# Relation stage of a graph kernel: one weighing an iteration, hots in three buffers, every eighth pair copied by VectorE

## The chip, the cores and the metric

One core of a Trainium2 chip. The metric is device microseconds of one execution; lower is better. A core has TensorE (PE; its weight loads are shown apart as PEld), VectorE (DVE), ScalarE (ACT), GpSimd (POOL) and SyncE (SP). Each runs its own list of instructions in order, and they wait for each other by semaphores.

## The reference

A graph network of 6250 nodes with 64 features and 200,000 edges, sorted by destination. A normalised layer with two graph convolutions comes first, then the relation layer, in which the change lies. With `h` the normalised features and 8 relation weights `W_r` (64x64):

```
deg = segment_sum(ones, dst)
hw  = einsum('nd,rdf->rnf', h, W)            # h W_r for each node and relation
M   = segment_sum(hw[etype, src] / deg[dst], dst)
x   = x + where(deg > 0, relu(0.2 * h + 0.8 * M), h)
```

## The kernel before, in words

`program` runs stages one after the other; `relate` (L1346) is the last but one. It computes `M` for two sets of destinations in one loop of 28 iterations (`z.ITERS`). About half of the destinations (3520) go by **gathered rows**: POOL gathers rows of the table `hw` from HBM by indirect DMA (L1463), 8 at a time in four slots, VectorE makes a one-hot matrix of their places in a window (L1506, "window hots"), and TensorE multiplies (L1609, `sum_group`); VectorE adds the window's sums to `sums` (L1514, `add_window`). The other destinations go by **dense adjacency**: 171 units of 16 destinations, 6 units an iteration, 3 ahead of the loop.

A unit is 8 *pairs* of destinations. For a pair, TensorE multiplies two one-hot matrices of its edges, `low` (the low part of the source) and `keys` (source block and relation), into one of two pair banks in PSUM (L1582, `build_pair`: two matmuls of 392 columns, one for each destination). That gives the counts of edges by source and relation. They are copied as fp16 to one of three unit buffers in SBUF (`evacuate`, L1395; ScalarE does it in `copy_pair`, L1398). Ten pairs later (`LAG`) TensorE uses the unit: `use_slice` (L1595) multiplies the 49 blocks of `h` (as two fp16 halves) with the counts of the unit, 6 or 7 blocks a step, and sums in one of two unit banks. So a *step* of TensorE's list is one pair, one slice, and after steps 2, 14, 26 and 38 of 48 a group of gathered rows.

The finished unit bank holds, for 16 destinations and 8 relations, the sum of `h` over the edges. VectorE scales it into `unit_sums` (`take_unit`, L1520). A *weighing* (`weigh`, L1620) multiplies it with the 8 matrices `W_r` and sums over relations: 8 fp32 matmuls of 64 weight columns, each in two records, moving every eighth fp32 of `unit_sums`. It takes 3 units, that is 48 columns, and runs after steps 14 and 38. ScalarE copies its result to `sums` (`place`, L1417).

Order and waits: VectorE makes the hots of 4 pairs as a *batch* (L1485 `low`, then four of L1488 `keys`), into one of two buffers; batch n waits until the pairs of batch n-2 are made. Pair n waits for its batch (`batch_made`) and, through `wait_copies` (L1569), until pair n-2 has been copied out of its bank (`by_act`). `VECTOR_EVERY = 0` keeps `by_vector` (L1336) false, so ScalarE copies all pairs, and waits for one semaphore, `pair_made`, or for the first pair of a unit for two (`unit_used`: the unit buffer is free).

Of the kernel before, what the change touches and what calls it, by code (L numbers as in the profile page):

```python
# [37 lines left out]
BANK = 512  # L38
# [5 lines left out]
PIECES = 3  # L44
# [4 lines left out]
UNIT = 16  # L49
UNITS = 6  # L50
# [1272 lines left out]
GROUP_STEPS = UNITS * UNIT_PAIRS // SLOTS  # L1323
WEIGH_UNITS = 3
VECTOR_EVERY = 0

# [9 lines left out]
def by_vector(n):  # L1336

    return VECTOR_EVERY > 0 and n % VECTOR_EVERY == VECTOR_EVERY - 1

# [6 lines left out]
def relate(nc, z, m, d, sem):  # L1346
# [16 lines left out]
    NEW = WEIGH_UNITS * UNIT  # L1363
    GROUPS = z.ALL_UNITS // WEIGH_UNITS
    PER = UNITS // WEIGH_UNITS
    DCOL = z.STEP * SLOTS * GATHERS * z.ITERS + 2 * P
    assert SLOTS * GATHERS * z.STEP == P and z.DENSE + P // 2 + span <= DCOL
    assert DCOL + UNIT * z.ALL_UNITS <= z.SEG * BANK and UNITS % 3 == 0 and UNITS % 2 == 0 and FIRST_UNITS == WEIGH_UNITS == 3
    assert FIRST % (2 * BATCH) == 0 and STEPS % (2 * BATCH) == 0 and LAG == UNIT_PAIRS + 2
    with ExitStack() as ctx:  # L1370
# [5 lines left out]
        sums = general.sums[:, :]  # L1376
        low = m.src_index[:, 0:P * BATCH].bitcast(BF16).rearrange("p (k w j) -> p k w j", k=2, j=BATCH)
        keys = general.hot[:, :, :].rearrange("p a b -> p (a b)")[:, 0:BATCH * z.PKEYS].bitcast(BF16)\
                      .rearrange("p (k j w) -> p k j w", k=2, j=BATCH)
        a_buf = [a.rearrange("p (k w) -> p k w", k=z.NB) for a in (  # L1380
# [4 lines left out]
        stage = [general.place[:, b0 * P:(b0 + n) * P] for b0, n in HALVES]  # L1385
        unit_sums = m.src_index[:, P * BATCH:P * BATCH + 2 * WEIGH_UNITS * P].bitcast(F32).rearrange("p (u w) -> p u w", w=P)
        zero16 = m.zeros[:, :].bitcast(BF16)
# [12 lines left out]
        with nc.Block() as block:  # L1400

            @block.scalar
            def _(a):
# [3 lines left out]
                with a.Else():  # L1407
# [6 lines left out]

                    def place(i, v):
                        a.wait_ge(weighted, PER * i + (v + 2))
                        a.copy(sums[0:z.D, bass.ds(NEW * PER * i + (DCOL + NEW * v), NEW)],  # L1417
                               tail_bank[0:z.D, 0:NEW]).then_inc(dense_placed, 1)

# [9 lines left out]
                    place(z.ITERS, 0)  # L1429
                    a.wait_ge(added, SLOTS * z.ITERS + 2)  # L1430
                    a.wait_ge(dense_placed, GROUPS + 1)
# [3 lines left out]
                    a.wait_ge(dense_placed, GROUPS + 2)  # L1435
                    for i in range(z.NB // CHUNK):
# [31 lines left out]
            def _(v):  # L1468
# [10 lines left out]
                with v.Else():  # L1479
                    def batch(i, n):  # L1480

                        if not isinstance(i, int) or n >= 2:
                            v.wait_ge(pair_made, STEPS * i + BATCH * (n - 1))
                        at = STEPS * i + (z.PB // 2 + BATCH * n)
                        v.tensor_tensor(low[:, n % 2, :, :], m.iota_low[:, :, 0:BATCH],  # L1485
                                        bcast(m.pair_low[:, bass.ds(at, BATCH)], 1, [P, P, BATCH]), ALU.is_equal)
                        for j in range(BATCH):
                            ins = v.tensor_scalar(keys[:, n % 2, j, :], m.iota_pair[:, :],  # L1488
                                                  m.pair_key[:, bass.ds(at + j, 1)], None, ALU.is_equal)
                        ins.then_inc(batch_made, 1)  # L1490
# [39 lines left out]
                    v.sem_inc(weighted, 1)  # L1530
                    v.wait_ge(weighted, 1)
                    window_hots(0, 0)
                    v.wait_ge(unit_used, 1)
                    v.tensor_scalar(unit_sums[:, 0, :], unit_bank[0][:, 0:P], m.unscale[:, 0:1], None,
                                    ALU.mult).then_inc(unit_taken, 1)
                    with v.Fori(0, z.ITERS) as i:
                        for j in range(STEPS // BATCH):
                            copy_before(i, FIRST // BATCH + j)
                            batch(i, FIRST // BATCH + j)
                            if j % 2 == 1:  # L1540
                                take_unit(i, (j + 1) // 2)
                            if j % 3 == 2:
                                window_hots(i, j // 3 + 1)
                                add_window(i, j // 3)
                    copy_before(z.ITERS, FIRST // BATCH + 1 if VECTOR_EVERY else 0)
                    for u in (1, 2):
                        take_unit(z.ITERS, u)
# [14 lines left out]
            def _(t):  # L1562
# [3 lines left out]
                with t.Else():  # L1566
# [8 lines left out]
                    def build_pair(i, n):  # L1575

                        if n % BATCH == 0:
                            t.wait_ge(batch_made, STEPS // BATCH * i + (n // BATCH + 1))
                        if n >= 2:
                            wait_copies(i, n - 1)  # L1580
                        for c in range(2):
                            mm = t.matmul(pair_bank[n % 2][:, c, 0:z.KEYS], low[:, n // BATCH % 2, :, n % BATCH],  # L1582
                                          keys[:, n // BATCH % 2, n % BATCH, c * z.KEYS:(c + 1) * z.KEYS],
                                          start=True, stop=True)
                        mm.then_inc(pair_made, 1)
# [54 lines left out]
                    weigh(z.ITERS, 0)  # L1640
                    t.wait_ge(added, SLOTS * z.ITERS + 2)
# [28 lines left out]
def program(nc, x, src, dst, etype, w1_1, w2_1, w1_2, w2_2, w3, out, stop=None):  # L1670
# [19 lines left out]
    with ExitStack() as ctx:  # L1690
# [40 lines left out]
        def later():  # L1731
            m.parts = sb("parts", [P, z.NB, PIECES * z.D + 1], BF16)
            m.halves = m.parts[:, :, :].rearrange("p b f -> p (b f)")[:, 0:z.NB * 2 * z.D].bitcast(F16)\
                              .rearrange("p (b k f) -> p b k f", k=2, f=z.D)
            m.pair_low = sb("pair_low", [P, z.PAIR_BLOCKS * z.PB], BF16)
            m.pair_key = sb("pair_keys", [P, z.PAIR_BLOCKS * z.PB], F32)
# [36 lines left out]
```

## Time and profile before

| | |
|---|---|
| time, median of 3 runs | 2698.54 us (2696.07 to 2699.34) |
| the profiled execution | 2696.39 us, of which the span is 2694.5 |
| granted clock of TensorE, mean | 0.94 of full speed |
| busy share of the span | PE 88%, PEld 70%, DVE 63%, ACT 61%, POOL 39% |
| relation stage | from about 1430 to 2683 us |

Busy time of an engine is the union of its instructions' records. Matmuls are pipelined, so the records of successive ones overlap, and their starts say more than their busy time. In the timeline, neighbours of the same kind are merged: "x8" is eight instructions in a row, and the second number is the length from the first's start to the last's end. A bracket tells idle time before and what ended it.

### The profile page before, as it was taken

The numbers are of one execution on the slowest core, as the hardware profiler recorded it, in microseconds if no ns is written. First come the engines' busy times: TensorE is split into PE (matmuls) and PEld (weight loads), VectorE is DVE, ScalarE is ACT, GpSimd is POOL, SyncE is SP. The second block draws the span as 40 slices with busy tenths as digits, with TensorE's granted clock in tenths as the row PEclk, the third lists the DMA queues.
The fourth block names the chain that finished last, engine by engine and source line by source line (L and its number), as shares of the span: only waits on it lengthen the run. The fifth ranks groups of instructions, "written<-read, shape, count | busy, mean of one in ns | idle before, by whom it ended". The sixth has DMA issues, their size and how long they took to land. (4 is left out here: it accounts for less than half of the span.)

```text
span 2694.5 us, 67659 instructions
## 1 busy us (share of the span) xinstructions
PE 2371.1 (88%) x21879; PEld 1882.4 (70%) x21879; DVE 1704.0 (63%) x4979; ACT 1643.6 (61%) x2433; POOL 1061.4 (39%) x1003
## 2 busy tenths in 40 slices
PE   0358888888879988998797999999999999999997
PEld 0245555555579987998435788788778878787886
DVE  8589999999931122002646666666666666666664
ACT  0069999999920002000236888888888788888874
POOL 3710000000000020002105777777777777777771
PEclk9879999999989987998558999999999999999997
DMA  5413333333379956996162111111111111111111
GB/s 171 142 77 137 137 131 131 131 138 136 131 297 362 351 198 231 356 366 232 68 270 90 49 49 49 49 49 49 49 49 49 49 49 49 49 49 49 49 49 32
DMA packets 101302, 346.77 MB, mean 129 GB/s; under 512 B 28132, under 2 KB 53524, under 8 KB 88724
## 3 DMA queue, kind: packets, MB, share of 16 engines
q1 hardware_dynamic: 65848, 280.36, 27.4%
q0 software_dynamic: 32384, 64.09, 9.1%
q10 hardware_dynamic: 3036, 1.93, 0.3%
q8 instruction: 14, 0.23, 0.0%
q14 instruction: 20, 0.16, 0.0%
HBM read 237.91 MB, written 120.60 MB: 133 GB/s over the span
## 5 line engine op out<-in xcount | busy, mean ns | idle before, releaser
L1463 POOL DMA_INDIRECT gathered_rows<-relation_rows,row_index x896 | 930.7, 1039 | 410.4 <-issue 410.4
L1582 PE MATMUL pair_bank<-general_hot_relation,src_index 128*128 128x392 bf16 x2736 | 710.7, 342 | 13.6 <-DVE general_hot_relation L1488 12.4
L1488 DVE TENSOR_SCALAR general_hot_relation<-iota_pair,pair_keys 128x784 bf16<-128x784 f16 x1368 | 496.2, 425 | 0.0
L1160 POOL DMA_INDIRECT pair_got<-pair_rows,pair_row x44 | 47.4, 1078 | 1100.6 <-SPq L1035 1087.8
L951 PE MATMUL sums<-parts,a_in 128*128 128x193 bf16 x4802 | 427.5, 251 | 36.2 <-DMA a_in<-adjacency 33.0
L951 PEld LDWEIGHTS sums<-parts,a_in 128*128 128x128 bf16 x4802 | 418.7, 142 | 45.3 <-DMA a_in<-adjacency 19.8
L619 DVE TENSOR_SCALAR key_hot_buf<-iota_keys,edge_fields_in 128x147 bf16<-128x147 f16 (+2 forms) x2107 | 433.8, 273 | 0.0
L1398 ACT CAST edge_fields_in<-pair_bank 128x784 f16<-128x784 f32 x456 | 337.5, 816 | 152.9 <-PE pair_bank L1582 152.8
L1485 DVE TENSOR_TENSOR src_index<-iota_low,pair_low 128x512 bf16<-128x512 bf16 x342 | 144.4, 422 | 415.1 <-PE pair_bank L1582 408.2
L1398 ACT CAST s<-pair_bank 128x784 f16<-128x784 f32 x456 | 337.6, 816 | 77.3 <-PE pair_bank L1582 77.3
L659 PE MATMUL pair<-key_hot_buf,low_hot_buf 128*128 128x392 bf16 (+2 forms) x2352 | 362.5, 288 | 15.3 <-issue 5.5
L659 PEld LDWEIGHTS pair<-key_hot_buf,low_hot_buf 128*128 128x128 bf16 x2352 | 285.5, 145 | 117.1 <-DVE key_hot_buf L619 72.4
L1398 ACT CAST unit_a<-pair_bank 128x784 f16<-128x784 f32 x456 | 332.1, 816 | 0.0
L697 ACT CAST a_buf<-pair 128x784 bf16<-128x784 f32 x392 | 297.1, 806 | 21.3 <-PE pair L659 21.3
L642 PE MATMUL degree<-a_buf,ident 128*128 128x392 bf16 x784 | 197.0, 333 | 80.0 <-ACT a_buf L697 79.8
L1582 PEld LDWEIGHTS pair_bank<-general_hot_relation,src_index 128*128 128x128 bf16 x2736 | 204.9, 121 | 75.6 <-DVE general_hot_relation L1488 12.7
L1133 ACT COPY uvt<-uv_turn 128x512 f32<-128x512 f32 (+1 forms) x28 | 14.9, 532 | 288.1 <-PE uv_turn L1107 287.3
L612 DVE TENSOR_TENSOR low_hot_buf<-iota_low,edge_fields_in 128x1536 bf16<-128x1536 bf16 x196 | 184.1, 939 | 2.3 <-PEq L635 2.3
L680 ACT ACTIVATE key_distance<-iota_keys,edge_fields_in 128x392 bf16<-128x392 f16 x247 | 149.5, 626 | 28.2 <-PEq L637 28.0
L984 DVE TENSOR_REDUCE s<-sums 128x192 f32 (+1 forms) x98 | 35.0, 358 | 199.7 <-PE sums L951 199.7
L686 ACT ACTIVATE key_hot_buf<-key_distance,ones 128x784 bf16<-128x784 bf16 x197 | 139.1, 706 | 19.2
L642 PEld LDWEIGHTS degree<-a_buf,ident 128*128 128x128 bf16 x784 | 51.9, 98 | 139.1 <-ACT a_buf L697 139.0
(233 smaller groups left out, 2806.0 us busy)
## 6 DMA issues: line engine op xcount, KB each, us to landing
a_in<-adjacency SPq DMA_DIRECT2D x98, 1568.0 KB, 8.6
adjacency<-a_buf SPq DMA_DIRECT2D x98, 784.0 KB, 3.3
relation_rows<-tab SPq DMA_DIRECT2D x7, 2048.0 KB, 6.6
gathered_rows<-relation_rows,row_index POOLq DMA_INDIRECT x896
relation_rows<-tab SPq DMA_DIRECT2D x7, 1536.0 KB, 5.3
edge_rows<-edge_fields SPq DMA_DIRECT2D x2, 3144.0 KB, 18.8
pair_rows<-edge_fields SPq DMA_DIRECT2D x2, 2820.0 KB, 18.3
out<-s SPq DMA_DIRECT2D x1, 1536.0 KB
```

Of the source, the lines that this page charges most:

```text
L612: v.tensor_tensor(low[:, k % 2, :, :], m.iota_low[:, :, :], bcast(m.low[:, bass.ds(z.CT * b + 12 * k, 12)], 1, [P, P, 12]), ALU.is_equal). ...
L619: ins = v.tensor_scalar(keys[:, k % 2, j, lo:hi], m.iota_keys[:, lo:hi], m.key[:, bass.ds(z.CT * b + 12 * k + j, 1)], None, ALU.is_equal)
L642: mm = t.matmul(degree[:, 0:z.KEYS], m.ident16[:, :], a_buf[:, q, c, :], start=False, stop=False)
L659: mm = t.matmul(bank[q % 2][:, c, lo:hi], low[:, at // 12 % 2, :, at % 12], keys[:, at // 12 % 2, at % 12, lo:hi], start=(j == 1), stop=(j ...
L680: ins = a.activation(distance[:, i, :], m.iota_keys[:, 0:z.KEYS], ACT.Abs, bias=m.key[:, bass.ds(z.CT * b + 12 * k + j, 1)], scale=-1.0)
L697: a.copy(a_buf[:, q, :, :], bank[q % 2][:, :, 0:z.KEYS]).then_inc(pair_copied, 1)
L951: mm = t.matmul(bank[u][:, 0:cols], a_in[:, u, k::z.NB], m.parts[:, k, :], start=(k == 0), stop=(k == z.NB - 1))
L1398: return copy(out, pair_bank[n % 2][:, :, 0:z.KEYS].rearrange("p c (k r) -> p c k r", r=z.R))
L1463: g.indirect_dma_start(rows[:, k, j, :], None, table, bass.IndirectOffsetOnAxis(ap=m.row_index[:, at:at + 1], axis=0)).then_inc(rows_in[k] ...
L1485: v.tensor_tensor(low[:, n % 2, :, :], m.iota_low[:, :, 0:BATCH], bcast(m.pair_low[:, bass.ds(at, BATCH)], 1, [P, P, BATCH]), ALU.is_equal)
L1488: ins = v.tensor_scalar(keys[:, n % 2, j, :], m.iota_pair[:, :], m.pair_key[:, bass.ds(at + j, 1)], None, ALU.is_equal)
L1582: mm = t.matmul(pair_bank[n % 2][:, c, 0:z.KEYS], low[:, n // BATCH % 2, :, n % BATCH], keys[:, n // BATCH % 2, n % BATCH, c * z.KEYS:(c + ...
```

## The change

`WEIGH_UNITS` goes from 3 to 6: one weighing an iteration, after step 38, of 96 columns, and one `place`, after step 39. The last one, behind the loop, takes the 3 units left. `unit_sums` holds 6 units once, no longer twice 3, and lies in the unused half of `parts`. Hots have three buffers (`DEPTH`); batch n waits for the pairs of batch n-3. `VECTOR_EVERY = 8`: pairs n with n mod 8 = 7 are copied by VectorE (`copy_pair`, L1492), the last pair of batch n-3 ahead of batch n where n is even, and `wait_copies` gets a second wait, for `by_dve`. Window hots move from slot j = 3k+2 of the iteration before their use to slot 3k+1 of their own group, and `take_unit` to even slots; the first of both leave the part ahead of the loop.

```diff
-WEIGH_UNITS = 3
-VECTOR_EVERY = 0
+WEIGH_UNITS = 6
+DEPTH = 3
+VECTOR_EVERY = 8
...
                         for s in range(STEPS):
                             if not by_vector(FIRST + s):
                                 copy_pair(i, FIRST + s)
-                            if s % (STEPS // PER) == 2 * BATCH + 7:
-                                place(i, s // (STEPS // PER))
+                            if s == WEIGH_STEP + 1:
+                                place(i, NEW)
...
-                        if not isinstance(i, int) or n >= 2:
-                            v.wait_ge(pair_made, STEPS * i + BATCH * (n - 1))
+                        if not isinstance(i, int) or n >= DEPTH:
+                            v.wait_ge(pair_made, STEPS * i + BATCH * (n - DEPTH + 1))
...
                     def copy_before(i, n):
-                        if n >= 2 and by_vector(BATCH * (n - 1) - 1):
-                            copy_pair(i, BATCH * (n - 1) - 1)
+                        p = BATCH * (n - DEPTH + 1) - 1
+                        if p >= 0 and by_vector(p):
+                            copy_pair(i, p)
...
-                        v.wait_ge(weighted, PER * i + (u // WEIGH_UNITS))
-                        v.tensor_scalar(unit_sums[:, u % (2 * WEIGH_UNITS), :], unit_bank[u % 2][:, 0:P],
+                        v.wait_ge(weighted, i + 1)
+                        v.tensor_scalar(unit_sums[:, u, :], unit_bank[u % 2][:, 0:P],
...
-                    window_hots(0, 0)
-                    v.wait_ge(unit_used, 1)
-                    v.tensor_scalar(unit_sums[:, 0, :], unit_bank[0][:, 0:P], m.unscale[:, 0:1], None,
-                                    ALU.mult).then_inc(unit_taken, 1)
                     with v.Fori(0, z.ITERS) as i:
                         for j in range(STEPS // BATCH):
                             copy_before(i, FIRST // BATCH + j)
                             batch(i, FIRST // BATCH + j)
-                            if j % 2 == 1:
-                                take_unit(i, (j + 1) // 2)
+                            if j % 2 == 0:
+                                take_unit(i, j // 2)
+                            if j % 3 == 1:
+                                window_hots(i, j // 3)
                             if j % 3 == 2:
-                                window_hots(i, j // 3 + 1)
                                 add_window(i, j // 3)
...
-                    def weigh(i, v):
-                        t.wait_ge(unit_taken, UNITS * i + WEIGH_UNITS * (v + 1))
-                        t.wait_ge(dense_placed, PER * i + (v + 1))
+                    def weigh(i, units):
+                        t.wait_ge(unit_taken, UNITS * i + units)
+                        t.wait_ge(dense_placed, i + 1)
                         t.nop(nofuse=True)
-                        at = WEIGH_UNITS * (v % 2)
-                        of = unit_sums[:, at:at + WEIGH_UNITS, :].rearrange("p u w -> p (u w)")
+                        of = unit_sums[:, 0:units, :].rearrange("p u w -> p (u w)")
                         for r in range(z.R):
-                            mm = t.matmul(tail_bank[0:z.D, 0:NEW], m.w3[:, r, :], of[:, r::z.R],
+                            mm = t.matmul(tail_bank[0:z.D, 0:units * UNIT], m.w3[:, r, :], of[:, r::z.R],
                                           start=(r == 0), stop=(r == z.R - 1))
...
-                            if s % (STEPS // PER) == 3 * BATCH + 2:
-                                weigh(i, s // (STEPS // PER))
+                            if s == WEIGH_STEP:
+                                weigh(i, UNITS)
```

## Rows read from the trace of the kernel before

**Rows 1.** The page: chain by line, and a group (busy us, mean ns).

```profile
PE pair_bank L1582 20%; PE general_turn_relation L1595 9%; PE unit_bank L1595 9%; PE window L1609 4%; PE general_acc_relation L1620 3%; PE window L1603 1%; PE window L1651 0%; PE unit_bank L1651 0%; DVE general_hot_relation L1488 0%; DVE general_sums_relation L1527 0%; DVE src_index L1485 0%; ACT edge_fields_in L1398 0%; DVE s L1552 0%; DVE s L1557 0%; ACT general_place_relation L1442 0%
...
L1398 ACT CAST s<-pair_bank 128x784 f16<-128x784 f32 x456 | 337.6, 816 | 77.3 <-PE pair_bank L1582 77.3
```

**Rows 2.** Chain in order of time, from 1200 us: start us, us, what.

```profile
1465.94 1.55 PE general_acc_relation L1620 x16
...
2647.11 1.55 PE general_acc_relation L1620 x16
```

**Rows 3.** Busy us of PE, PEld, DVE, ACT, POOL, then clock, 1600:2600.

```profile
1600.00:2600.00 1000.00, 1000.00 (x10668) 800.15 (x10667) 663.23 (x1728) 820.62 (x1166) 773.13 (x745) 1.00 0.19 49
```

**Rows 4.** Timeline of TensorE, 1808.3 to 1822 us: start us, us, what.

```profile
1808.45 1.11 PE L1609 MATMUL window<-window_hot,gathered_rows 128*128 128x128 f32 x8
1809.48 1.62 PE L1620 MATMUL general_acc_relation<-src_index,w 128*64 128x48 f32 x16
1811.04 0.52 PE L1582 MATMUL pair_bank<-general_hot_relation,src_index 128*128 128x392 bf16 x2
...
1814.01 0.50 PE L1582 MATMUL pair_bank<-general_hot_relation,src_index 128*128 128x392 bf16 x2
...
1814.69 0.52 PE L1582 MATMUL pair_bank<-general_hot_relation,src_index 128*128 128x392 bf16 x2
...
1818.28 0.52 PE L1582 MATMUL pair_bank<-general_hot_relation,src_index 128*128 128x392 bf16 x2
...
1820.07 1.11 PE L1609 MATMUL window<-window_hot,gathered_rows 128*128 128x128 f32 x8
1821.02 0.52 PE L1582 MATMUL pair_bank<-general_hot_relation,src_index 128*128 128x392 bf16 x2
```

**Rows 5.** Timeline of ScalarE, 1803 to 1822 us.

```profile
1811.60 0.81 ACT L1398 CAST edge_fields_in<-pair_bank 128x784 f16<-128x784 f32 x1 [2.73 <-PE pair_bank L1582]
...
1812.39 5.83 ACT L1398 CAST unit_a<-pair_bank 128x784 f16<-128x784 f32 x8
1818.19 2.24 ACT L1398 CAST s<-pair_bank 128x784 f16<-128x784 f32 x3
```

**Rows 6.** Timeline of VectorE, 1811 to 1822 us.

```profile
1811.70 0.42 DVE L1485 TENSOR_TENSOR src_index<-iota_low,pair_low 128x512 bf16<-128x512 bf16 x1 [3.92 <-PE pair_bank L1582]
1812.05 1.42 DVE L1488 TENSOR_SCALAR general_hot_relation<-iota_pair,pair_keys 128x784 bf16<-128x784 f16 x4
...
1813.73 1.22 DVE L1506 TENSOR_TENSOR window_hot<-iota_row,in_window 128x1024 fp32r<-128x1024 f32 x1
1814.86 0.32 DVE L1514 TENSOR_TENSOR general_sums_relation<-window,general_sums_relation 128x156 f32 x1
...
1815.42 1.52 DVE L1488 TENSOR_SCALAR general_hot_relation<-iota_pair,pair_keys 128x784 bf16<-128x784 f16 x4
```

**Rows 7.** Waits, 1250 to 2690 us: total us, times, longest us.

```profile
PE pair_bank L1582 <- DVE general_hot_relation L1488: 12.4, 3, 10.1
```

**Rows 8.** Timeline of TensorE, 2662.1 to 2664 us.

```profile
2663.14 0.83 PE L1651 MATMUL unit_bank<-ident_twice,general_place_relation 128*128 128x64 f32 x6
```

**Rows 9.** TensorE's groups by line, 2655 to 2664.05 us: busy us, mean ns.

```profile
L1620 PE MATMUL general_acc_relation<-src_index,w 128*64 128x48 f32 x16 | 1.6, 268 | 0.5 <-DVE src_index L1520 0.5
...
L1651 PE MATMUL unit_bank<-ident_twice,general_place_relation 128*128 128x64 f32 x6 | 0.8, 275 | 0.0
```

**Rows 10.** VectorE's groups by line and shape, 1330 to 1420 us.

```profile
L1295 DVE COPY ht<-h_turn 64x512 f32<-64x512 f32 x6 | 4.0, 672 | 0.0
...
L1295 DVE COPY ht<-h_turn 64x384 f32<-64x384 f32 x6 | 3.2, 539 | 0.0
```

**Rows 11.** Timeline of all engines, 1430 to 1455 us.

```profile
1433.84 3.21 DVE L1527 MEMSET general_sums_relation<- 128x3776 f32 x1 [0.73 <-issue]
...
1446.73 2.35 DVE L1529 MEMSET general_sums_relation<- 64x2752 f32 x1 [0.62 <-issue]
...
1452.47 0.52 PE L1582 MATMUL pair_bank<-general_hot_relation,src_index 128*128 128x392 bf16 x2 [2.00 <-DVE general_hot_relation L1488]
```

More of the change, by code:

```diff
@@ L1363, in relate @@
     NEW = WEIGH_UNITS * UNIT
-    GROUPS = z.ALL_UNITS // WEIGH_UNITS
-    PER = UNITS // WEIGH_UNITS
+    LAST = FIRST_UNITS * UNIT
+    WEIGH_STEP = STEPS - BATCH * 2 - 2
     DCOL = z.STEP * SLOTS * GATHERS * z.ITERS + 2 * P
     assert SLOTS * GATHERS * z.STEP == P and z.DENSE + P // 2 + span <= DCOL
-    assert DCOL + UNIT * z.ALL_UNITS <= z.SEG * BANK and UNITS % 3 == 0 and UNITS % 2 == 0 and FIRST_UNITS == WEIGH_UNITS == 3
-    assert FIRST % (2 * BATCH) == 0 and STEPS % (2 * BATCH) == 0 and LAG == UNIT_PAIRS + 2
+    assert DCOL + UNIT * z.ALL_UNITS <= z.SEG * BANK and UNITS % 3 == 0 and UNITS % 2 == 0 and FIRST_UNITS % 3 == 0 and UNITS == WEIGH_UNITS
+    assert FIRST % (DEPTH * BATCH) == 0 and STEPS % (DEPTH * BATCH) == 0 and LAG == UNIT_PAIRS + 2
     with ExitStack() as ctx:
@@ L1376, in relate @@
         sums = general.sums[:, :]
-        low = m.src_index[:, 0:P * BATCH].bitcast(BF16).rearrange("p (k w j) -> p k w j", k=2, j=BATCH)
-        keys = general.hot[:, :, :].rearrange("p a b -> p (a b)")[:, 0:BATCH * z.PKEYS].bitcast(BF16)\
-                      .rearrange("p (k j w) -> p k j w", k=2, j=BATCH)
+        low = m.src_index[:, 0:DEPTH * P * BATCH // 2].bitcast(BF16).rearrange("p (k w j) -> p k w j", k=DEPTH, j=BATCH)
+        two_keys = general.hot[:, :, :].rearrange("p a b -> p (a b)")[:, 0:BATCH * z.PKEYS].bitcast(BF16)\
+                          .rearrange("p (k j w) -> p k j w", k=2, j=BATCH)
+        keys = [two_keys[:, 0], two_keys[:, 1],
+                m.tile_base[:, 0:BATCH * z.PKEYS // 2].bitcast(BF16).rearrange("p (j w) -> p j w", j=BATCH)]
         a_buf = [a.rearrange("p (k w) -> p k w", k=z.NB) for a in (
@@ L1385, in relate @@
         stage = [general.place[:, b0 * P:(b0 + n) * P] for b0, n in HALVES]
[L1386 removed]
+        unit_sums = m.pieces[:, z.NB * P:z.NB * P + 2 * WEIGH_UNITS * P].bitcast(F32)\
+                           .rearrange("p (u w) -> p u w", w=P)
         zero16 = m.zeros[:, :].bitcast(BF16)
@@ L1413, in copy_pair, with place @@
                         evacuate(a.copy, n).then_inc(by_act, 1)
[L1415 to L1418, printed above, removed]
+                    def place(i, width):
+                        a.wait_ge(weighted, i + 2)
+                        a.copy(sums[0:z.D, bass.ds(NEW * i + DCOL, width)],
+                               tail_bank[0:z.D, 0:width]).then_inc(dense_placed, 1)
                     for n in range(FIRST):
@@ L1480, in batch @@
                     def batch(i, n):
-                        if not isinstance(i, int) or n >= 2:
-                            v.wait_ge(pair_made, STEPS * i + BATCH * (n - 1))
+                        if not isinstance(i, int) or n >= DEPTH:
+                            v.wait_ge(pair_made, STEPS * i + BATCH * (n - DEPTH + 1))
                         at = STEPS * i + (z.PB // 2 + BATCH * n)
-                        v.tensor_tensor(low[:, n % 2, :, :], m.iota_low[:, :, 0:BATCH],
+                        v.tensor_tensor(low[:, n % DEPTH, :, :], m.iota_low[:, :, 0:BATCH],
                                         bcast(m.pair_low[:, bass.ds(at, BATCH)], 1, [P, P, BATCH]), ALU.is_equal)
                         for j in range(BATCH):
-                            ins = v.tensor_scalar(keys[:, n % 2, j, :], m.iota_pair[:, :],
+                            ins = v.tensor_scalar(keys[n % DEPTH][:, j, :], m.iota_pair[:, :],
                                                   m.pair_key[:, bass.ds(at + j, 1)], None, ALU.is_equal)
@@ L1539, in _ @@
                             batch(i, FIRST // BATCH + j)
-                            if j % 2 == 1:
-                                take_unit(i, (j + 1) // 2)
+                            if j % 2 == 0:
+                                take_unit(i, j // 2)
+                            if j % 3 == 1:
+                                window_hots(i, j // 3)
                             if j % 3 == 2:
-                                window_hots(i, j // 3 + 1)
                                 add_window(i, j // 3)
-                    copy_before(z.ITERS, FIRST // BATCH + 1 if VECTOR_EVERY else 0)
-                    for u in (1, 2):
+                    for n in range(FIRST // BATCH, FIRST // BATCH + DEPTH):
+                        copy_before(z.ITERS, n)
+                    for u in range(FIRST_UNITS):
                         take_unit(z.ITERS, u)
@@ L1581, in build_pair @@
                         for c in range(2):
-                            mm = t.matmul(pair_bank[n % 2][:, c, 0:z.KEYS], low[:, n // BATCH % 2, :, n % BATCH],
-                                          keys[:, n // BATCH % 2, n % BATCH, c * z.KEYS:(c + 1) * z.KEYS],
+                            mm = t.matmul(pair_bank[n % 2][:, c, 0:z.KEYS], low[:, n // BATCH % DEPTH, :, n % BATCH],
+                                          keys[n // BATCH % DEPTH][:, n % BATCH, c * z.KEYS:(c + 1) * z.KEYS],
                                           start=True, stop=True)
@@ L1731, in later @@
         def later():
-            m.parts = sb("parts", [P, z.NB, PIECES * z.D + 1], BF16)
-            m.halves = m.parts[:, :, :].rearrange("p b f -> p (b f)")[:, 0:z.NB * 2 * z.D].bitcast(F16)\
-                              .rearrange("p (b k f) -> p b k f", k=2, f=z.D)
+            width = z.NB * (PIECES * z.D + 1)
+            m.pieces = sb("parts", [P, width + 1], BF16)
+            m.parts = m.pieces[:, 0:width].rearrange("p (b f) -> p b f", b=z.NB)
+            m.halves = m.pieces[:, 0:z.NB * 2 * z.D].bitcast(F16).rearrange("p (b k f) -> p b k f", k=2, f=z.D)
             m.pair_low = sb("pair_low", [P, z.PAIR_BLOCKS * z.PB], BF16)
```

9 lines of the change are left out of this document (4 added, 5 removed).

## The prediction

> **What bounds the kernel now.** I read the page's chain first: what ended last goes through TensorE's lines L1582, L1595, L1609 and L1620 [rows 1]. All four are in the relation stage, so the chain in order of time comes next: the weighing (L1620) recurs 56 times from 1465.94 to 2647.11 us, every 1181.17/55 = 21.476 us [rows 2]. Two make an iteration: 42.95 us, and 28 iterations are 1203 us of the profiled 2694.5. Third, the busy time in the middle of the stage: TensorE busy for all of 1000 us, ScalarE 82%, VectorE 66%, clock at full speed [rows 3].
>
> That 100% hides waiting, because a matmul's record ends long after the next one has started. So I read starts in TensorE's timeline [rows 4]. A step is a pair (two matmuls of 392 columns) and a slice (six of 128). From the pair at 1814.01 to the next is 0.68 us: a step without waiting. But the five steps from 1814.69 to 1818.28 take 3.59, 0.718 each. Two of these are 1.436 us, against 1.36 of work. Why: pair n+2 goes into the bank of pair n, and waits for its copy. The pair's row lasts 0.52 [rows 4], ScalarE's cast 0.816 [rows 1], and 0.10 remains for the two hand-overs. 0.52 + 0.816 + 0.10 = 1.436: the loop through one bank, end to end, sets the pace. ScalarE begins 0.04 after a pair ends (1811.04 + 0.52; cast at 1811.60) [rows 4, 5], so it isn't behind; each copy is long. The hots are early: VectorE sat 3.92 us waiting for TensorE before a batch [rows 6], while TensorE waited 12.4 us for hots in the whole stage, 10.1 of it once [rows 7], at the stage's start.
>
> **The change part by part**, per iteration of 42.95 us.
>
> *One weighing instead of two.* A weighing takes 1811.04 - 1809.48 = 1.56 us, and the window's matmuls before it hold 0.08 more than where none follows (1.03 against 0.95) [rows 4]: 2 x 1.64 = 3.28. It is 16 records; with the last at 0.27 [rows 9] the starts are (1.62 - 0.27)/15 = 0.090 apart, which leaves 0.12 of lead-out. The new one has 16 of 96 columns, not 48. No row has 96 columns in such pairs of fp32 records at this clock. Nearest is the last transposition with 64: six take 0.83, one of them 0.275, so (0.83 - 0.275)/5 = 0.111 [rows 8, 9]. From 48 to 64 columns the price rises by 0.021, which gives 0.153 at 96; I take 0.155: 16 x 0.155 + 0.20 = 2.68, a gain of **0.60**. Ends: 0.090 if columns were free (gain 1.64), 0.180 if the price is all columns (gain 0.20). A rule speaks for the second end: the Trainium skill, "SBUF — State Buffer", section "Door 1: The DMA port swizzle", says that SBUF is read in lines of 16 bytes and that each access to a new line pays. The weighing reads every eighth fp32, 32 bytes apart, so each column would pay. No row separates this from the slope; by the rule the forecast would be 0.40 x 28 = 11 us higher.
>
> *Six of 48 pairs copied by VectorE.* The bank's loop then has VectorE's copy in it. VectorE copies fp32 from PSUM in 0.672 us for 512 elements, 0.539 for 384 [rows 10]: 1.04 ns an element, 0.955 for 784, which is 0.14 longer than ScalarE's. It also starts later: the pair that ended at 1811.56 released ScalarE at 1811.60, VectorE at 1811.70 [rows 5, 6], 0.10 more. Part of that is address arithmetic which this copy lacks, though it has a second wait. I take 0.14 + 0.10 = 0.24; six: **+1.44**. Ends: nothing (VectorE in ScalarE's time), and 0.31 each, 1.9, if the copy scales with its elements (0.672 x 784/512 = 1.03). Below nothing only if ScalarE's rate were the bound, a rival below. One thing is returned: the first pair of each unit costs ScalarE two waits in a row. Its eight casts start (5.83 - 0.816)/7 = 0.716 apart, the last at 1817.40; the next starts at 1818.19, 0.79 later, so 0.07 late [rows 5]. That pair now follows VectorE's and lies in the other bank, while TensorE is held anyway: six times 0.07, **-0.42**.
>
> *Two waits ahead of every pair.* `wait_copies` now waits for ScalarE's count and then for VectorE's, so the wait that ends last is mostly not the last one in the queue. The trace of before has no such pair on TensorE; the nearest row is ScalarE's two waits just read, 0.07. Odd pairs hold VectorE's copies (n = 7 mod 8). In that bank 18 of 24 loops go through ScalarE, and 4 span a group's pause, in which the copy is done anyway: 14 x 0.07 = **+0.98**. Ends: 0 (the second wait is read while the first is pending) and 18 x 0.07 = 1.26.
>
> *Hots three deep, the order on VectorE.* No gain: there is next to no wait that a third buffer could take away [rows 7]. What matters is whether copies are late. VectorE now issues a copy, then a batch (0.35 + 1.42 = 1.77), then in some slots a window's hots (1.13 to the next start) [rows 6]. Four steps are 2.87 us; a batch and hots are 2.90. So the copies of pairs 23 and 47 (mod 48), which stand behind such a slot, begin just on time, the other four with room. VectorE's load goes from 66% to 66 + 6 x 0.955/42.95 = 80%. Hots of a window are now made in the slot before their group, not a group ahead: that slot starts eight steps (5.7 us) before they are needed and holds at most 0.96 + 1.77 + 0.35 + 1.13 = 4.2, which leaves 1.5. In the window's addition VectorE waits for the group as before; queued behind it are a batch needed eight steps later and, twice, the copy of a pair made after the group. POOL's gathers and their queue keep their order. Cost: nothing; if those 1.5 us went, TensorE would wait at the group for what is missing.
>
> *Start and end of the stage.* TensorE waited 2.00 us for the seventh batch, behind a memset of 2.35, a window's hots and a unit's sum [rows 11]. The last two leave. But the copy of pair 15 now stands behind that memset, and the copy of pair 7 behind two batches and the memset of 3.21, each some 2 us after its pair. I take +1.5 us once; between -2.0 and +4.
>
> Sum: -0.60 + 1.44 - 0.42 + 0.98 = +1.40 us an iteration, x 28 = 39.2, + 1.5 = 40.7. The profiled execution took 2696.4 us (1.9 of it outside the span), so **2737 us**. The median shown is 2698.5, 2.1 above the profiled run; the sum doesn't resolve that.
>
> **Rivals.**
> 1. *ScalarE's rate is the bound* (faster). For: its casts stand back to back, with idle time shown only at pauses [rows 5]. Then six fewer let steps fall from 0.718 to 0.68 where they aren't free already, about 34 of 48: -1.3, with the weighing -1.9, x 28 = -53: 2643 us. Against: a cast starts 0.04 after its pair ends, so it waits for TensorE. Chance 0.08.
> 2. *Columns are nearly free in the weighing and the second wait is hidden* (faster): -1.64 + 1.44 - 0.42 + 0 = -0.62, x 28 = -17, + 1.5: 2681. It decides where the weighing of 96 columns takes under about 2.2 us. For: the window's eight matmuls, also fp32, stream 128 columns each in 0.95/8 = 0.119 [rows 4]. Against: each of these is one record, and 64 columns in two already cost 0.111. Chance 0.14.
> 3. *Second wait hidden, all else as I have it*: +0.42, 12 + 1.5: 2710. Chance 0.18.
> 4. *Copies come late behind window hots*: pairs 23 and 47 have no margin; if VectorE's work runs 10% longer, as four keys did at 1815.42 (1.52 against 1.42) [rows 6], each is 0.29 late, +0.58 an iteration, 16 us more: 2753. Against: VectorE has room in all other slots. Chance 0.12.
>
> **How the numbers follow.** The forecast has 0.48, with its own range 2718 to 2756. A measurement of this kernel tells about 0.2% (5.4 us) from no change, so "same" is 2693 to 2704. Slower: 0.48, 0.12 and 0.18, less 0.08 for values near zero in between: 0.70. Same: those 0.08 and 0.03 from rival 2's upper part: 0.11. Faster: 0.19. The range of 8 in 10 reaches down to rival 2 without its tail, and up to rival 4 with the dearer copy: 2685 to 2764.
>
> **What would show it.** Right: steps without VectorE's copy at 0.73 to 0.75 instead of 0.718; two steps after each pair n = 7 mod 8, one longer by about 0.2; VectorE's copy near 0.95; the weighing 2.5 to 2.7 us; TensorE still "busy" throughout. Wrong: a copy of 0.82 or less, steps near 0.68, or a weighing below 2.2. If the period between weighings is under 42.9 us, the sum is wrong in sign.

## The result, and the profile of the changed kernel

The changed kernel takes **2739.98 us** (median of four runs, 2737.99 to 2742.12) against 2697.31 before (four runs): a ratio of 1.0157, 95% interval 1.0141 to 1.0173. That is 43 us slower, where the sum of the prediction had 40.7 (2737). The sum came out, but not by its own terms, as the trace shows at once.

First the page: the chain by engine, and two groups (busy us, mean ns of one, idle before, releaser).

```profile
PE 39%; DVE 6%; issue 2%; DVEq 0%; ACT 0%; ACTq 0%
...
L1467 POOL DMA_INDIRECT gathered_rows<-relation_rows,row_index x896 | 980.7, 1095 | 410.8 <-issue 409.9
...
L1402 ACT CAST s<-pair_bank 128x784 f16<-128x784 f32 x399 | 301.1, 815 | 115.4 <-PE pair_bank L1584 113.6
```

VectorE and "issue" (time in which an engine waited for nothing that the profile shows) are in the chain now; in [rows 1] it was TensorE's, but for entries of 0%. ScalarE's cast takes as long as before. The middle of the stage answers to [rows 3] (busy us of PE, PEld, DVE, ACT, POOL, then the clock). Below it stands the one wait of TensorE that the same stretch lists (total us, times, longest us):

```profile
1600.00:2600.00 1000.00, 972.30 (x9909) 766.57 (x9908) 753.07 (x1794) 708.14 (x965) 782.35 (x715) 0.98 0.18 47
```

```profile
PE window L1611 <- issue: 22.2, 14, 1.9
```

TensorE is no longer busy throughout: 14 times it stops at a group's window matmuls, and its clock is not quite full. POOL's record points to the reason: fewer gathers (715, not 745) take longer in all (782 us, not 773). The weighings in the chain in order of time (start us, us, what), for [rows 2]:

```profile
1487.38 2.92 PE general_acc_relation L1622 x16
1530.59 2.92 PE general_acc_relation L1622 x16
...
1660.20 2.92 PE general_acc_relation L1622 x16
1703.38 2.92 PE general_acc_relation L1622 x16
1747.82 2.96 PE general_acc_relation L1622 x16
1794.11 2.96 PE general_acc_relation L1622 x16
...
2688.35 2.91 PE general_acc_relation L1622 x16
```

Five iterations take 43.20 each ((1703.38 - 1487.38)/5), only 0.25 more than the 42.95 of before. The next two take 44.44 and 46.29, and all 27 from 1487.38 to 2688.35 take 44.48 on average. So the change costs TensorE 0.25 an iteration at first; a loss that begins later costs 1.28 more.

Now TensorE's timeline, for [rows 4]: steps, a step behind VectorE's copy, and a weighing.

```profile
1809.39 0.52 PE L1584 MATMUL pair_bank<-general_hot_relation,src_index 128*128 128x392 bf16 x2
...
1811.54 0.52 PE L1584 MATMUL pair_bank<-tile_base,src_index 128*128 128x392 bf16 x2
...
1812.41 0.52 PE L1584 MATMUL pair_bank<-tile_base,src_index 128*128 128x392 bf16 x2
...
1838.11 2.99 PE L1622 MATMUL general_acc_relation<-parts,w 128*64 128x96 f32 x16
1841.03 0.52 PE L1584 MATMUL pair_bank<-general_hot_relation,src_index 128*128 128x392 bf16 x2
```

The three steps up to 1811.54 take 0.717 each, as before: the second wait ahead of every pair costs nothing. The step behind VectorE's copy takes 0.87. The weighing takes 1841.03 - 1838.11 = 2.92 us, 3.00 with the 0.08 that the window matmuls ahead of it hold, where two took 3.28 [rows 4]: 0.28 gained.

The late loss comes from the gathers. POOL's timeline and VectorE's, just ahead of a group:

```profile
1786.29 1.09 POOL L1467 DMA_INDIRECT gathered_rows<-relation_rows,row_index  x1 [0.30 <-issue]
1787.69 2.73 POOL L1467 DMA_INDIRECT gathered_rows<-relation_rows,row_index  x1 [0.30 <-issue]
1790.72 0.94 POOL L1467 DMA_INDIRECT gathered_rows<-relation_rows,row_index  x1 [0.30 <-issue]
```

```profile
1784.60 0.98 DVE L1402 CAST s<-pair_bank 128x784 f16<-128x784 f32 x1 [0.92 <-PE pair_bank L1584]
...
1787.41 1.22 DVE L1511 TENSOR_TENSOR window_hot<-iota_row,in_window 128x1024 fp32r<-128x1024 f32 x1
1788.54 0.42 DVE L1489 TENSOR_TENSOR src_index<-iota_low,pair_low 128x512 bf16<-128x512 bf16 x1
1788.88 1.42 DVE L1492 TENSOR_SCALAR tile_base<-iota_pair,pair_keys 128x784 bf16<-128x784 f16 x4
```

The group's last gather, at 1787.69, takes 2.73 where others take 0.94: it began just inside VectorE's window hots, which now run straight into a batch. Then TensorE's timeline right behind it, and single microseconds with the granted clock (after the count of instructions):

```profile
1789.99 0.24 PE L1605 MATMUL window<-zeros 1*128 1x156 bf16 x1
1792.17 1.94 PE L1611 MATMUL window<-window_hot,gathered_rows 128*128 128x128 f32 x8 [1.94 <-issue]
1794.04 3.04 PE L1622 MATMUL general_acc_relation<-parts,w 128*64 128x96 f32 x16
1797.01 0.84 PE L1584 MATMUL pair_bank<-general_hot_relation,src_index 128*128 128x392 bf16 x2
...
1799.30 0.49 PE L1584 MATMUL pair_bank<-general_hot_relation,src_index 128*128 128x392 bf16 x2
```

```profile
1791.00:1792.00 1.00, 0.00 (x0) 1.00 0.22 66
1792.00:1793.00 1.00, 0.83 (x4) 0.58 0.30 66
1793.00:1794.00 1.00, 1.00 (x6) 0.50 0.24 66
...
1798.00:1799.00 1.00, 1.00 (x8) 0.51 0.22 66
1799.00:1800.00 1.00, 1.00 (x15) 1.00 0.19 53
```

The window matmuls begin 2.18 us behind the zeros instead of 0.17, since the group's last gathered rows have only just come. After that stop the clock goes from 2.4 to 1.2 GHz for some 6.8 us: a pair takes 0.84, not 0.52. There are 15 such stops (1.41 to 2.18 us behind the zeros), 25.1 us beyond the usual 0.17. The periods are 27 x 1.28 = 34.6 us too long. The rest, some 9.5, lies in the slow clock behind the stops: from a stop to the next group TensorE takes longer than in the first iterations, 9.4 us over the 15.

### The profile page after: what moved, and what is told of

Its sections match the earlier page's. It is cut to its first block and busy times, and to the rows that moved or that the text cites. A ratio compares the mean times of both kernels' runs of the same rounds, so it can differ in the third digit from the quotient of the medians.

```text
span 2737.7 us, 67756 instructions
## 1 busy us (share of the span) xinstructions
PE 2369.2 (87%) x21431; PEld 1878.2 (69%) x21431; DVE 1850.0 (68%) x5149; ACT 1539.5 (56%) x2234; POOL 1110.4 (41%) x1003
## 5 line engine op out<-in xcount | busy, mean ns | idle before, releaser
L1467 POOL DMA_INDIRECT gathered_rows<-relation_rows,row_index x896 | 980.7, 1095 | 410.8 <-issue 409.9
L1584 PE MATMUL pair_bank<-general_hot_relation,src_index 128*128 128x392 bf16 x1824 | 478.4, 345 | 18.2 <-DVE general_hot_relation L1492 10.0
L1402 ACT CAST s<-pair_bank 128x784 f16<-128x784 f32 x399 | 301.1, 815 | 115.4 <-PE pair_bank L1584 113.6
L659 PE MATMUL pair<-key_hot_buf,low_hot_buf 128*128 128x392 bf16 (+2 forms) x2352 | 354.0, 287 | 11.1 <-issue 5.6
L1402 ACT CAST unit_a<-pair_bank 128x784 f16<-128x784 f32 x399 | 295.9, 816 | 88.2 <-PE pair_bank L1584 86.2
L1492 DVE TENSOR_SCALAR general_hot_relation<-iota_pair,pair_keys 128x784 bf16<-128x784 f16 x912 | 329.5, 424 | 0.0
L1402 ACT CAST edge_fields_in<-pair_bank 128x784 f16<-128x784 f32 x399 | 296.4, 816 | 42.4 <-PE pair_bank L1584 42.4
L1584 PE MATMUL pair_bank<-tile_base,src_index 128*128 128x392 bf16 x912 | 237.6, 343 | 3.2 <-DVE s L1402 1.8
L1584 PEld LDWEIGHTS pair_bank<-general_hot_relation,src_index 128*128 128x128 bf16 x1824 | 139.8, 120 | 67.7 <-DVE unit_a L1402 12.2
L1492 DVE TENSOR_SCALAR tile_base<-iota_pair,pair_keys 128x784 bf16<-128x784 f16 x456 | 163.0, 420 | 0.0
```

Of the source, the lines that this page charges most:

```text
L659: mm = t.matmul(bank[q % 2][:, c, lo:hi], low[:, at // 12 % 2, :, at % 12], keys[:, at // 12 % 2, at % 12, lo:hi], start=(j == 1), stop=(j ...
L1402: return copy(out, pair_bank[n % 2][:, :, 0:z.KEYS].rearrange("p c (k r) -> p c k r", r=z.R))
L1467: g.indirect_dma_start(rows[:, k, j, :], None, table, bass.IndirectOffsetOnAxis(ap=m.row_index[:, at:at + 1], axis=0)).then_inc(rows_in[k] ...
L1492: ins = v.tensor_scalar(keys[n % DEPTH][:, j, :], m.iota_pair[:, :], m.pair_key[:, bass.ds(at + j, 1)], None, ALU.is_equal)
```

## The experiments

Theory G (gathers): VectorE's new order holds POOL's gathers, which become the bound. Theory D (load): six more copies load VectorE, and that is what starves POOL. Each run is compared with runs of the kernel before that were taken beside it (medians 2695 to 2698 us); in the code, "..." marks what is left out.

**hots_back**: the change, with the window hots where they stood.

```diff
+                    window_hots(0, 0)
                     with v.Fori(0, z.ITERS) as i:
...
-                            if j % 3 == 1:
-                                window_hots(i, j // 3)
                             if j % 3 == 2:
+                                window_hots(i, j // 3 + 1)
                                 add_window(i, j // 3)
```

> The changed kernel with the window hots put back where they stood before the change (slot 3k+2, ahead of the window's addition, one made ahead of the loop). Theory G: in the changed kernel the window hots run straight into the next batch, a gather of POOL that falls there is held for up to 2.7 us, 32 gathers then need 32 x 1.40 = 44.8 us where TensorE's own iteration is 43.2, and from the seventh iteration on TensorE waits for rows. Then here: gathers again 1.34 us apart, no wait of TensorE for rows, iterations of 43.2 to the end, 2696.4 + 28 x 0.25 + 1 = 2704 us. Theory D: the six copies load VectorE (66% to 76%) and that is what holds POOL; then this stays at 2735 to 2742 us.

2705.74 us, ratio 1.004 (1.0026 to 1.0054): as theory G said. TensorE never stops at a group. The first and the last weighing of the loop in the chain:

```profile
1487.91 2.92 PE general_acc_relation L1622 x16
...
2652.03 2.91 PE general_acc_relation L1622 x16
```

An iteration takes 43.11 to 43.12, and the gathers get further ahead, from 13 us at the first group to about 30, until their four slots are full.

**no_copies**: the change with the hots in the new place, and no copies on VectorE.

```diff
-VECTOR_EVERY = 8
+VECTOR_EVERY = 0
```

> The changed kernel with all pairs copied by ScalarE, window hots left in their new place. Theory G: gathers are held as in the changed kernel, 1.40 us apart or more, and set the pace once their lead of some 10 us is used up: TensorE's own iteration is 42.95 - 0.28 = 42.67, the gathers' 44.8, so 5 iterations of lead and 23 x 2.1 = 48 us: about 2696 - 8 + 48 = 2736 us. Theory D: without the copies the gathers are at 1.34 us and only the weighing's gain is left: 2689 us.

2686.24 us, 0.9965 (0.9954 to 0.9977): as theory D said, against G. So neither was whole. The new place costs nothing without the copies, and the copies starve nothing in the old place; only both together do.

**weigh_only**: both edits at once, so that the weighing and the third buffer are left.

```diff
-VECTOR_EVERY = 8
+VECTOR_EVERY = 0
...
+                    window_hots(0, 0)
...
-                            if j % 3 == 1:
-                                window_hots(i, j // 3)
                             if j % 3 == 2:
+                                window_hots(i, j // 3 + 1)
                                 add_window(i, j // 3)
```

> The changed kernel without both: all pairs copied by ScalarE, and window hots in their old place; one weighing an iteration and three hot buffers remain. Both theories: no hold of the gathers. It sizes the weighing: by the changed kernel's rows (2.92 us against twice 1.56 and two lead-ins of 0.08) the gain is 0.28 an iteration, 2697 - 8 = 2689 us; by the prediction's 0.60 it would be 2680; if fewer pauses of TensorE let ScalarE's copies lag more, no gain: 2697.

2686.38 us, 0.9968 (0.9957 to 0.998). The first and the last weighing of the loop:

```profile
1479.58 2.91 PE general_acc_relation L1622 x16
...
2631.33 2.92 PE general_acc_relation L1622 x16
```

That is 42.65 to 42.66 an iteration: the weighing gains 0.30. With hots_back the six copies cost 43.11 - 42.65 = 0.46.

**weigh_contig**: weigh_only, with the unit sums stored by relation, so that a weighing reads 96 numbers side by side, not 32 bytes apart.

```diff
-                        v.tensor_scalar(unit_sums[:, u, :], unit_bank[u % 2][:, 0:P],
+                        v.tensor_scalar(unit_sums[:, :, UNIT * u:UNIT * (u + 1)].rearrange("p r d -> p d r"),
+                                        unit_bank[u % 2][:, 0:P].rearrange("p (d r) -> p d r", r=z.R),
...
-                            mm = t.matmul(tail_bank[0:z.D, 0:units * UNIT], m.w3[:, r, :], of[:, r::z.R],
+                            mm = t.matmul(tail_bank[0:z.D, 0:units * UNIT], m.w3[:, r, :], unit_sums[:, r, 0:units * UNIT],
```

> As weigh_only, but VectorE writes the unit sums sorted by relation, so that the weighing's matmuls read 96 fp32 side by side and no longer every eighth. If the price of a column comes from the 32-byte step, the 16 records fall from 0.176 us each towards the 0.119 of the window's matmuls of 128 columns: 16 x 0.119 + 0.2 = 2.1 us, 0.8 less an iteration, 2666 us. If it is the price of a column of fp32 in such record pairs, the weighing stays near 2.9 us and the time at that of weigh_only.

2671.27 us, 0.9912 (0.9893 to 0.9932). Its weighing in TensorE's timeline:

```profile
1818.05 1.53 PE L1622 MATMUL general_acc_relation<-parts,w 128*64 128x96 f32 x16
1819.52 0.52 PE L1585 MATMUL pair_bank<-general_hot_relation,src_index 128*128 128x392 bf16 x2
```

It takes 1.47 us from start to start instead of 2.92, for the same columns: the price of my term was the stride. The rule of the Trainium skill that the prediction weighed ("SBUF — State Buffer", section "Door 1: The DMA port swizzle") spoke for just this, and the runs agree: records come 0.175 apart at a stride of 32 bytes, 0.083 side by side. TensorE's own iteration is 41.20 here, but only for two; then the gathers (1321 ns apart, 32 an iteration) hold it to 42.0 to 42.4.

**seven_gathers**: the change with the last of a group's eight gathers left out behind the first four groups, and TensorE's wait for rows lowered to match.

```diff
-                        for j in range(GATHERS):
+                        for j in range(GATHERS if n < SLOTS else GATHERS - 1):
...
-                        t.wait_ge(rows_in[k], 16 * GATHERS * i + 16 * GATHERS)
+                        t.wait_ge(rows_in[k], 16 * (GATHERS - 1) * i + 16 * GATHERS)
```

> The changed kernel, with the last of each group's eight gathers left out after the first four groups, so that one window row set of eight stays old (its output is not the reference's); VectorE's and ScalarE's orders are as in the change. Theory G (POOL's gathers, held by VectorE's new order, have become the bound): a gather starts about every 1400 ns, so 28 of them need some 39.2 us of an iteration of 43.2; TensorE never waits for rows, the weighings stay 43.2 us apart to the end, and the time is about 2740 less 34, 2705 us (2700 to 2710). Theory V (VectorE's window batches or copies themselves come late to TensorE, and the gathers are only seen beside it): the weighings go on drifting to 44 to 46 us apart and the time stays at 2735 to 2742.

2705.93 us, 1.0037 (1.0024 to 1.005). The first and the last weighing of the loop:

```profile
1485.35 2.92 PE general_acc_relation L1622 x16
...
2653.03 2.92 PE general_acc_relation L1622 x16
```

An iteration takes 43.16 to 43.29 to the end, with no stop at a group: theory G's number. VectorE's order is untouched, so it is the gathers that TensorE waits for, and not hots or copies that come late.

**copies_only**: the kernel before with every eighth copy on VectorE, and nothing else.

```diff
-VECTOR_EVERY = 0
+VECTOR_EVERY = 8
```

> The kernel before with every eighth copy on VectorE and nothing else: two weighings, hots two batches deep in their old place. If the depth of the hots doesn't matter, the six copies cost what they cost in the kernel with the hots put back, 0.46 us per iteration: 2696 + 28 x 0.46 = 2709 (2704 to 2714). If copies queue behind the window hots and come late where the batches have only two buffers, some 1.7 us per iteration are added: 2745 to 2760.

2738.55 us, 1.0157 (1.0132 to 1.0181): I expected 2709, or 2745 to 2760 if copies came late, and missed both. VectorE's timeline, and TensorE's waits from 1600 to 2600 us (total us, times, longest us):

```profile
1876.22 1.42 DVE L1488 TENSOR_SCALAR general_hot_relation<-iota_pair,pair_keys 128x784 bf16<-128x784 f16 x4
1877.57 1.21 DVE L1506 TENSOR_TENSOR window_hot<-iota_row,in_window 128x1024 fp32r<-128x1024 f32 x1
1878.69 0.31 DVE L1514 TENSOR_TENSOR general_sums_relation<-window,general_sums_relation 128x156 f32 x1
1878.92 0.96 DVE L1398 CAST s<-pair_bank 128x784 f16<-128x784 f32 x1
```

```profile
PE pair_bank L1582 <- DVE s L1398: 13.4, 45, 0.3
PE pair_bank L1582 <- DVE general_hot_relation L1488: 9.1, 45, 0.3
```

With two buffers a batch can't start until TensorE has used one, the copy stands behind the hots and the addition, and TensorE waits both for copies and for batches: 44.49 an iteration, 1.54 more than before. So the third buffer is worth about 44.49 - 0.30 - 43.11 = 1.08 an iteration, an estimate by difference, which counts the new order of `take_unit` as part of it. It is worth that only with copies on VectorE: without them (weigh_only) nothing is left over beside the weighing's 0.30.

**contig_copies** and **contig_new_place**: weigh_contig with the copies (first diff), or with the hots in the new place (second).

```diff
-VECTOR_EVERY = 0
+VECTOR_EVERY = 8
```

```diff
-                    window_hots(0, 0)
...
+                            if j % 3 == 1:
+                                window_hots(i, j // 3)
                             if j % 3 == 2:
-                                window_hots(i, j // 3 + 1)
                                 add_window(i, j // 3)
```

> The changed kernel with the window hots back in their old place and the unit sums written sorted by relation, so that the weighing reads 96 numbers side by side; the copies on VectorE stay. With the sorted sums alone, TensorE's own iteration was 41.20 us and the gathers, 42.3 us per iteration, set the time (2671). Theory G: gathers depend on when VectorE works, not on how much; with the hots in the old place and the copies in, they were 1331 ns apart at a TensorE pace of 43.1 with their lead still growing. If they can go at 41.3 us per iteration as that growth says, TensorE sets the pace with 41.20 + 0.46 = 41.66 and the time is 2671 - 28 x 0.6 = 2654 (2650 to 2662). Rival: the copies take nothing from the gathers' 42.3 us, the gathers stay the bound, and the time is 2671 (2667 to 2676).

> Sorted unit sums, no copies on VectorE, and the window hots in the change's new place. If the new place costs the gathers by itself (theory G without the copies), they are over 1330 ns apart and the time goes to 2690 to 2710, above the 2671 of the same kernel with the hots in the old place. If the new place costs only together with the copies, the gathers go on at some 42.3 us per iteration and the time is 2671 (2665 to 2676).

contig_copies: 2666.43 us, 0.9879 (0.986 to 0.9897), at 41.67 an iteration as theory G said; its time lies between the two expected ones, since the first weighing comes some 8 us later than in contig_new_place (59.9 against 52.0 us behind the stage's first pair). contig_new_place: 2658.55, 0.9859 (0.9838 to 0.988): better than either case, so the new place alone doesn't harm the gathers, it helps them here: 41.75 an iteration, with TensorE stopping at one group in four where it stops at two in weigh_contig.

**split_hots**: the change, with a group's hots made by eight instructions that have one tensor input each. **contig_split**: contig_new_place with the same.

```diff
-                        v.tensor_tensor(hot[:, k % 2, :, :], bcast(m.iota_row[:, 0:WIN], 1, [P, GATHERS, WIN]),
...
+                        for j in range(GATHERS):
+                            ins = v.tensor_scalar(hot[:, k % 2, j, :], m.iota_row[:, 0:WIN],
...
```

> The changed kernel with the window hots of a group made by eight VectorE instructions with one tensor input each (128x128, a scalar per partition for the window), in place of one instruction of 1.21 us with two tensor inputs; place and order as in the change. In the trace of the changed kernel the gathers that begin while no window hots run take 0.98 us on average and 1.14 at most, those that begin inside them 1.45 and 2.32 on average. Theory H (it is the one long instruction with two tensor inputs that holds a gather): gathers begin about every 1330 ns as with the hots in the old place, TensorE doesn't wait for rows, the weighings stay some 43.2 us apart and the time is 2705 us (2700 to 2715, since eight instructions may take VectorE longer than one). Rival (what holds them is VectorE working without a pause behind the hots, whatever their form): gathers stay some 1400 ns apart and the time is 2735 to 2745.

> Sorted unit sums, no copies on VectorE, the hots in the change's new place, and made by eight instructions with one tensor input. With one instruction TensorE waited 0.7 us at every fourth group for gathered rows, 41.77 us per iteration and 2658.6 in all, where its own pace is 41.20. Theory H: the gathers keep up with 41.20, and the time is 2658.6 - 27 x 0.57 = 2643 (2640 to 2650). Rival (working without a pause): the gathers still set the pace, 2656 to 2665.

split_hots takes 2729.82 us, 1.0118 (1.0094 to 1.0141): between the two times expected. The groups of POOL and of VectorE's hots, and TensorE's longest wait, 1600 to 2600 us:

```profile
L1467 POOL DMA_INDIRECT gathered_rows<-relation_rows,row_index x734 | 729.0, 993 | 271.0 <-issue 220.1 <-PE window L1613 50.9
```

```profile
L1512 DVE TENSOR_SCALAR window_hot<-iota_row,in_window 128x128 fp32r<-128x128 f32 x728 | 150.6, 289 | 0.0
```

```profile
PE pair_bank L1586 <- DVE unit_a L1402: 22.2, 45, 0.6
```

The hold is gone: gathers take 0.99 on average, not 1.095 (one of 734 over 1.5), and POOL now waits for TensorE (50.9 us). The edit changes two things at once, the inputs and the length of an instruction; eight short instructions with two tensor inputs each were not tried. What I mis-sized is the price: the eight take 1.65 us from the first to the end of the last, not 1.22, the copy behind them comes late, and TensorE's own iteration is 44.05. Without copies there is room for that: contig_split takes **2649.83 us**, 0.983 (0.9806 to 0.9854), in the range expected, at its own 41.21 for most of the stage. It is the fastest version here. Of the change it keeps the single weighing, the third buffer and the new place; the copies on VectorE are what it leaves out.

## Why the prediction came out, point by point

In us per iteration: before 42.95; weighing -0.30 (weigh_only); copies with a third buffer +0.46 (hots_back); the hots' new place +0.09 of TensorE's own time (43.20); waits for gathered rows and the clock behind them +1.28: 44.48. That is 1.53 x 28 = 42.8 us. From its first pair to the weighing behind the loop the stage takes 44.73 longer, so 1.9 lie at its start and end. It began 1.56 earlier in the changed kernel's profiled execution, which leaves the 43.17 between the two executions. I had +1.40 an iteration, with other terms:

- *One weighing*: 0.60 forecast, 0.28 to 0.30 measured. The slope from 48 to 64 columns was the wrong row to lean on; the strided reads took the dear end.
- *Six copies*: VectorE's copy takes 0.97 (0.955 forecast), but a step behind it 0.87 (1812.41 - 1811.54), 0.15 more and not 0.24. Net 0.46, not 1.02: mis-sized. What is returned at the first pair of a unit holds: 6 x 0.15 - 0.46 = 0.44, where I had 0.42.
- *Two waits ahead of every pair*: +0.98 forecast, nothing measured; the end that I had kept as 0 holds. Steps stay at 0.717. TensorE's sequencer passes the second wait while the pair before is still running: in the changed kernel at 1810.21, 0.6 us ahead of the pair at 1810.82. ScalarE's two waits were no likeness for it.
- *Start and end*: +1.5 forecast, 1.9 measured.
- *Hots three deep, the order on VectorE*: the step that failed. "POOL's gathers and their queue keep their order. Cost: nothing" looked at the queue alone. With the 0.28, 0.46 and 0 that the first three terms turned out to be, the sum would have been near 2703 to 2706, the time of hots_back; the gathers' hold, which no term and no rival had, brought the rest. So the number came out by luck: too much charged for copies and waits stood in for a hold that was charged at nothing.
- *Rivals*: the second wait was hidden, as rivals 2 and 3 had it. Rival 4's copies behind window hots are what copies_only shows, at two buffers; in the change the third buffer takes most of that away. The steps behind the two copies that follow hots take 0.85 and some 0.95 there, 0.80 and 0.88 in hots_back, which accounts for the 0.09 of the new place.
- *The signs named*: VectorE's copy near 0.95 came true. Steps of 0.73 to 0.75, a weighing of 2.5 to 2.7 and TensorE busy throughout did not.

What the hold is: in the changed kernel, from 1600 to 2600 us, 625 of 715 gathers begin while no window hots run; they take 0.98 on average and 1.14 at most. Of those that begin inside hots, the 45 with a batch straight behind the hots take 2.32 on average, the 45 with VectorE's copy behind them 1.49. Before, such gathers took 1.17 (46) and 1.50 (47): there the window's addition stands between the hots and the next batch [rows 6]. One of them in POOL's timeline of before, inside the hots that begin at 1813.73 [rows 6]:

```profile
1814.58 1.18 POOL L1463 DMA_INDIRECT gathered_rows<-relation_rows,row_index  x1 [0.30 <-issue]
```

It ends 0.82 us behind those hots, and so do nearly all: in the ten versions that make the hots with one instruction, 525 gathers begin in the first 1.0 us of it (from 1600 to 2600 us), and 474 of them end 0.81 to 0.84 behind it, whenever they began. The other 51 belong to the change (45) and seven_gathers (6). In the change they end some 0.8 us behind the next instruction, the batch's `low` (27), or behind its second `keys` (18), as the one at 1787.69 does.

So a gather that comes earlier is held longer, and the gathers fall into step with the hots. POOL issues a gather every 1.34 us before, 32 an iteration, 42.96 of 42.95 us; in weigh_only it is 42.65 of 42.65 and in contig_copies 41.67 of 41.67, and POOL has next to no wait for TensorE in any of the three. An equal pace doesn't tell what POOL can do. contig_split does, where no long hots hold it and its lead over TensorE melts away: 1.295 us apart, 41.4 an iteration. That was near the bound already, with the rows of a group gathered 10 to 11 us before TensorE used them, and I looked at neither number. In the first iterations of the change gathers come 1.39 apart, some 44.45 an iteration, 1.25 behind TensorE's 43.20. Their lead at an iteration's last group goes from 9.2 us to 1.7 in six iterations, and there TensorE stops for the first time.

The Trainium skill, "SBUF — State Buffer", section "Who interferes with whom", says that VectorE with two SBUF inputs contends with a GpSimd instruction that reads SBUF, and that the loser waits. The runs agree as far as split_hots goes, though its instructions are also shorter: with one input next to no gather hangs on the hots. Why some wait through part of the batch behind the hots as well stays open. The traces show where such gathers begin: 0.26 to 0.61 us into hots with a batch straight behind. In no_copies and contig_new_place the same hots run into a batch, but the gathers begin at 0.20 or from 0.86 on, and none of those takes over 1.9 us. So I read it as a matter of phase, which copies and new place together bring about; that was not tried by itself.

## What to carry to other kernels

A resource whose own pace comes near the bound's (here 41.4 of 42.95 us) is a second bound, however idle it looks at 77%: take its items per iteration times the time that one needs from start to start, and its lead over whoever uses it, before calling its cost nothing. An equal pace alone shows only that the two run in step. A right total proves no term; undo each part alone, and also the parts in pairs. Before halving the count of small matmuls, see whether their operand is read side by side: that was worth 1.45 us a weighing, against 0.30 for the halving.

## What the runs showed of the hardware that I had not expected

- Behind 12 of the changed kernel's 15 stops (TensorE idle for 1.2 to 1.9 us) the granted clock was at 1.2 GHz: ten times for some 3.4 us, twice for 6.8. Behind three it stayed at 2.4 GHz, among them one of 2.01 us (behind the zeros at 2104.29); the length of a stop doesn't tell which. The stops of weigh_contig and contig_new_place, at most 0.7 us of idle time, left it at full speed to the end of the loop.
- The strided weighing took 3.04 us at the low clock and 2.99 at the full one, and 1.53 with its operand side by side: its reads set it, not TensorE's clock.
- Eight instructions of 128x128 on VectorE took 1.65 us where one of 128x1024 took 1.22, each with a record of 0.29.
